# Products of probabilities and values split by heads into two column groups of the array, in a fused attention and feed-forward kernel

## The chip, the cores and the metric

The kernel runs on the 8 NeuronCores of one Trainium2 chip, four on each of two dies. The time is the device time of the slowest core in microseconds (us). Every core runs the same program on its own rows; they exchange nothing.

## What is computed

One transformer block on x of 2048 x 1024, all in fp32: a layer norm modulated by a small product, causal attention with 32 query heads on 8 key and value heads of 32 columns, an output projection, a gated residual, a second modulated layer norm, and a feed-forward part whose weights are 4-bit codes with scales and low-rank additions. What bears on the change is attention:

```python
scores = jnp.einsum('bhqd,bhkd->bhqk', q, k_h) / math.sqrt(HEAD_DIM)
scores = jnp.where(causal[None, None], jnp.finfo(scores.dtype).min, scores)
attn = jax.nn.softmax(scores, axis=-1)
ctx = jnp.einsum('bhqk,bhkd->bhqd', attn, v_h)
```

Four query heads share each key and value head, so there are 8 groups of 4 heads.

## The kernel before, in words

Each core owns two tiles of 128 query rows, one from the lower and one from the upper half of the sequence ("low" and "high"). It makes keys and values of all tokens itself (to about 290 us of the profile), stores them to DRAM, and reads them back by head group in the attention loop (to about 616 us). The output projection, the second layer norm and the feed-forward part follow. Units of 4-bit weights are decoded all along: ScalarE runs six chained activations on each (`line`, L606 to L625) and VectorE three further operations (`decode`, L827 to L855). The ends of the third (L855) release SyncE, which stores the decoded unit and loads codes and scales of a later one (`load_unit`, L378 to L398).

Each engine's order is written out by hand and the engines are tied by counting semaphores. SyncE issues nearly all DMAs in program order; ScalarE issues the row of maxima.

Per head group there are NS = 17 steps (`STEPS`, L167), one for each slot of 128 keys: "low" 0, "high" 0, seven "var" slots and "high" 1 to 8. A fixed slot (low or high) is seen by one of the two query tiles. A variable slot is seen by the low or the high tile, depending on the core: two masked copies of its keys bring the right queries to the scores, and two masked copies of its values bring the product to the right output rows. One iteration of the loop on TensorE (L1303 to L1312) does for step s:

- `scores` (L1262): keys times the 512 columns of queries (4 heads of 128 rows) into one of two PSUM banks; two matmuls for a variable slot (L1274), one for a fixed slot (L1277), four small ones more on the diagonal (L1280). The row of maxima is a 97th row of queries, and step 0 waits for it.
- `score_block` (L1228): at nine of the steps (`MAX_AT`, L173) a block of scores of the next group, from which VectorE takes row maxima (`row_max`, L987, with L998, L1000 and L1002).
- `values` (L1283 to L1296): the product of step s - 2 (`LAG`). ScalarE has made the probabilities in between (L782, one exponential of 128 x 512 per step).
- at step 13 `turn_max` (L1256): the maxima turned into a row, which VectorE copies (L1020) and ScalarE sends by DMA into the queries of the next group after the exponential of step 15 (`store_max`, L767 to L770).

The product in `values` has the values of the slot as weights and the 512 columns of probabilities as the moving operand. It accumulates over the steps in one PSUM bank `o` (128 rows, 512 columns). Rows 0 to 31 are the low tile's context, 32 to 63 its sums of probabilities, 64 to 95 and 96 to 127 the same for the high tile. A fixed slot's weights have 64 columns (`v_fix`: values and a column block of ones) and write 64 rows; a variable slot's have 128 (`v_var`: for each of the two masks the values and the mask). VectorE's `divide` (L1024 to L1049) turns the sums, takes reciprocals and writes the normalised context in eight multiplications (L1046); for groups 0 to 6 it runs in the next round, between the sixth and the seventh block maximum.

Values come with `load_values` (L494 to L505): one DMA for the fixed slots and one for each masked copy of the variable slots, in pieces of 128 bytes. At the start SyncE issues the values of group 0, waits for the keys of group 0, then issues the keys and queries of group 1 (`load_keys`, L481) and its values; later loads are issued two groups ahead. VectorE fills the constant parts of `v_fix` and `v_var` once (L980 to L985).

TensorE records two weight loads and two matmuls for one fp32 matmul, and one of each for the scores, which are in another 32-bit format.

Of the kernel before, what the change touches and what calls it, by code (L numbers as in the profile page):

```python
# [16 lines left out]
P = 128  # L17
# [5 lines left out]
HD = 32  # L23
NH = 32
NKV = 8
HPG = NH // NKV
DKV = NKV * HD
KC = DKV // P
OWN = 2 * P
# [11 lines left out]
DMA = 16  # L41
HALF = 512
# [116 lines left out]
NVAR = LOW - 1  # L159
NFIX = LOW + 1  # L160
HIGH_AT = LOW * P
VAR_AT = NFIX * P
KEYS = VAR_AT + 2 * NVAR * P
# [4 lines left out]
NS = len(STEPS)  # L168
# [9 lines left out]
PT_RING = 4  # L178
GROUP_BUFS = 3
# [13 lines left out]
GATE_AT = (NF // 2, NF // 2 + 2)  # L193


class Chain:


# [35 lines left out]
def adaln_block(nc, x_d, cos_d, sin_d, kones_d, vmask_d, bias_d, ident_d, tri_d, c_d, wmod_d, wkv_d, wq_d, wo_d, gcodes_d, ucodes_d,  # L234
                dcodes_d, gscale_d, uscale_d, dscale_d, lora_a_d, lora_b_d, dlora_a_d, dlora_at_d, dlora_b_d, out_d):
    outer = ExitStack()
    with outer:
        def sb(name, shape, dt=F32, on=outer):
            return on.enter_context(nc.sbuf_tensor(name + "_sb", shape, dt))

        def sem(name):
            return outer.enter_context(nc.semaphore(name))
# [3 lines left out]
        v_d = nc.dram_tensor("v_scratch", (NKV, P, VSLOTS, HD), F32).ap()  # L246
# [35 lines left out]
        with ExitStack() as st:  # L282

            ks, qs = zip(*((sb(f"ks{b}", [ROWS, KEYS], F32R, on=st), sb(f"qs{b}", [ROWS, 2, HPG, P], F32R, on=st)) for b in range(GROUP_BUFS)))
            assert KEYS + 2 * HPG * P <= 4 * D
            v_fix = [sb(f"v_fix{b}", [P, NFIX, 2 * HD], on=st) for b in range(GROUP_BUFS)]
            v_var = [sb(f"v_var{b}", [P, NVAR, 4 * HD], on=st) for b in range(GROUP_BUFS)]
            pt = [sb(f"pt{b}", [P, HALF], on=st) for b in range(PT_RING)]
            ctx_t = sb("ctx_t", [P, KD, OWN], on=st)
            wo = sb("wo", [P, KD, D], on=st)  # L290
        with ExitStack() as st:
            gu_ring = [sb(f"gu_ring{b}", [P, D], on=st) for b in range(2 * RING)]
            y_t = [sb(f"y_t{t}", [P, D], on=st) for t in range(2)]
            x1 = [sb(f"x1_{t}", [P, D], on=st) for t in range(2)]
            h2 = sb("h2", [P, KD, OWN], on=st)
            dlora_b = sb("dlora_b", [R, D], on=st)
            x3 = [sb(f"x3_{b}", [P, OWN], on=st) for b in range(3)]
            relu = [sb(f"relu{b}", [P, OWN], on=st) for b in range(2)]
            z = [sb(f"z{u}", [R, OWN], on=st) for u in range(3)]

            small = 2 * RING * D + 4 * D + KD * OWN + D + 8 * OWN
            sb("gap", [P, GROUP_BUFS * (KEYS + 2 * HPG * P + (NFIX + 2 * NVAR) * 2 * HD) + PT_RING * HALF - small], on=st)
            d_ring = [sb(f"d_ring{b}", [P, D], on=st) for b in range(D_RING)]
            lora_b = [sb(f"lora_b{b}", [R, 2, P], on=st) for b in range(RING)]
        outer.enter_context(nc.sbuf_tensor("room", [P, 122 * 256], F32))
# [28 lines left out]
        kq_in, v_in, row_in = ([sem(f"{n}{b}") for b in range(GROUP_BUFS)] for n in ("kq_in", "v_in", "row_in"))  # L334
# [19 lines left out]
        def v_stores_before(b):  # L354
            return sum(3 if i else 2 for i in range(b % 2, b, 2))
# [19 lines left out]
        with nc.Block() as block:  # L375
            @block.sync
            def _(sp):
# [116 lines left out]
                def load_values(g):  # L494
                    b = g % GROUP_BUFS
                    if g == 0:
                        for parity in range(2):
                            sp.wait_ge(v_out[parity], DMA * v_stores_before(NBLK + parity))
                    if g >= GROUP_BUFS:
                        sp.wait_ge(p_used, NS * (g - GROUP_BUFS + 1))  # L500
                    sp.dma_start(v_fix[b][:, :, 0:HD], v_d[g][:, 0:NFIX, :]).then_inc(v_in[b], DMA)
                    for m in range(2):
                        at = NFIX + m * NVAR
                        sp.dma_start(v_var[b][:, :, 2 * m * HD:(2 * m + 1) * HD], v_d[g][:, at:at + NVAR, :]).then_inc(v_in[b], DMA)


                for b in range(2):
# [9 lines left out]
                sp.wait_ge(first_over, 4)  # L517

                load_values(0)
                sp.wait_ge(kq_in[0], 9 * DMA)  # L520
                load_keys(1)
                load_values(1)
                for g in range(NKV):
                    if g == 0:

                        sp.wait_ge(row_in[0], DMA)
                    if g + 2 < NKV:
                        load_keys(g + 2)
                        load_values(g + 2)
                    sp.dma_start(wo[:, g, :], wo_d[:, g, :]).then_inc(wo_in, DMA)  # L530
                    for n in range(sent, units_of_group[g + 1] + UNIT_BUFS):
                        load_unit(n)
                        sent = n + 1
# [289 lines left out]
            def _(dve):  # L823
# [155 lines left out]
                dve.wait_ge(first_over, 4)  # L979
                for b in range(GROUP_BUFS):  # L980
                    dve.memset(v_fix[b][:, :, HD:2 * HD], 1.0)
                    for m in range(2):
                        last = dve.tensor_copy(v_var[b][:, :, (2 * m + 1) * HD:(2 * m + 2) * HD],
                                               vmask[:, m, :].unsqueeze(2).to_broadcast([P, NVAR, HD]))
                last.then_inc(v_set, 1)  # L985

# [37 lines left out]
                def divide(g):  # L1024

                    o = o_ps[g % 2]
                    dve.wait_ge(p_used, NS * (g + 1))
                    if g:
                        dve.wait_ge(o_copied, g)

                    chain.link(dve.transpose(turned[:], o))
                    for t in range(2):
                        sums = slice((2 * t + 1) * HD, (2 * t + 2) * HD)
                        last = dve.reciprocal(rec_col[sums, :], turned[sums, :].rearrange("p (b c) -> p b c", c=HD)[:, :, 0])
                    chain.link(last)
                    for t in range(2):
                        sums = slice((2 * t + 1) * HD, (2 * t + 2) * HD)
                        last = dve.transpose(rec[2 * t * HD:(2 * t + 1) * HD, :].rearrange("p (b c) -> p b c", c=HD),
                                             rec_col[sums, :].unsqueeze(2).to_broadcast([HD, HALF // HD, HD]))
                    last.then_inc(rec_step, 1)  # L1040
                    dve.wait_ge(rec_step, g + 1)
                    for t in range(2):
                        at = 2 * t * HD
                        for hh in range(HPG):
                            head = slice(hh * P, (hh + 1) * P)
                            last = dve.tensor_tensor(ctx_t[hh * HD:(hh + 1) * HD, g, t * P:(t + 1) * P], o[at:at + HD, head],  # L1046
                                                     rec[at:at + HD, head], ALU.mult)
                    last.then_inc(o_copied, 1)
# [37 lines left out]
                for i, f in enumerate(FEED):  # L1086
# [10 lines left out]
                    if i in GATE_AT:  # L1097
                        half = GATE_AT.index(i)
# [8 lines left out]
            def _(pe):  # L1107
# [175 lines left out]
                def values(g, s):  # L1283

                    kind, j = STEPS[s]
                    at, b, o = g * NS + s, g % GROUP_BUFS, o_ps[g % 2]
                    if s == 0:
                        pe.wait_ge(v_in[b], 3 * DMA * (g // GROUP_BUFS + 1))
                        if g >= 2:
                            pe.wait_ge(o_copied, g - 1)  # L1290
                    pe.wait_ge(p_ready, at + 1)
                    if kind == "var":
                        to, w = o, v_var[b][:, j, :]
                    else:
                        to, w = (o[0:2 * HD, :] if kind == "low" else o[2 * HD:4 * HD, :]), v_fix[b][:, j, :]
                    pe.matmul(to, w, pt[at % PT_RING][:], start=(s < 2), stop=(s == NS - 1), skip_group_check=True).then_inc(p_used, 1)  # L1296

                for j in range(NMAX):
                    score_block(0, j)
# [3 lines left out]
                for at in range(NKV * NS + LAG):  # L1303
                    g, s = divmod(at, NS)
# [13 lines left out]
                for t in range(2):  # L1318
                    for half in range(2):
                        for k in range(KD):  # L1320
                            if k == KD - 1:

                                pe.wait_ge(o_copied, NKV)
                            last = pe.matmul(y_ps[t][:, half, :], ctx_t[:, k, t * P:(t + 1) * P], wo[:, k, half * HALF:(half + 1) * HALF],  # L1324
                                             start=(k == 0), stop=(k == KD - 1))
                    last.then_inc(o_done, 1)
                for t in range(2):
                    pe.wait_ge(n2_ready, t + 1)
                    for k in range(KD):
                        last = pe.transpose(wide_ps[t][:, k, :], y_t[t][:, k * P:(k + 1) * P], ident[:])  # L1330
# [5 lines left out]
                for u in range(2):  # L1336
                    for k in range(KD):
                        last = pe.matmul(z_ps[:, u * OWN:(u + 1) * OWN], lora_a[:, u, k, :], h2[:, k, :], start=(k == 0), stop=(k == KD - 1))
# [54 lines left out]
                for t in range(2):  # L1393
                    for half in range(2):
                        last = pe.matmul(y_ps[t][:, half, :], z[2][:, t * P:(t + 1) * P], dlora_b[:, half * HALF:(half + 1) * HALF],
                                         start=False, stop=True)
# [88 lines left out]
```

## Time and profile before

| what | value |
|---|---|
| median of 3 runs | 972.16 us (967.32 to 973.5) |
| profiled execution | 968.73 us |
| span of its slowest core (core 3) | 966.9 us, mean granted TensorE clock 0.898 |
| spans of the other cores | 939.5 to 956.1 us, clock 0.904 to 0.917 |
| busy on core 3 | TensorE 820.9 us (85%), ScalarE 595.0 (62%), VectorE 527.1 (55%) |

The profiled execution's time is that of the whole launch; the span runs from the first to the last instruction of the core. The granted clock is a share of 2.4 GHz; the profile shows the levels 0.5 and 1.0. In the rows, PE is TensorE, PEld its weight loads, DVE VectorE, ACT ScalarE, SP SyncE and SPq its DMA queue. A row of a timeline or chain has a start and a length in us from the span's start; L1296 is line 1296 of the kernel, and a time in brackets is how long the engine sat idle before, with what ended it.

### The profile page before, as it was taken

How to read it: one execution, taken by the hardware profiler on the slowest of the kernel's cores; microseconds unless marked ns; L12 is line 12 of the kernel's file. 1: busy time of each engine (PE TensorE's matmuls, PEld its weight loads, DVE VectorE, ACT ScalarE, POOL GpSimd, SP SyncE). 2: the span in 40 equal slices, each digit the busy share in tenths (PEclk: the TensorE clock that was granted, in tenths of full speed). 3: DMA queues.
4: the chain of work that ended last, by engine and by line, in shares of the span. 5: the costliest groups of instructions: out<-in, count | busy, mean ns of one | idle time of the engine just before them, and what ended most of it. 6: DMA issues, size and time to landing. Idle time of an engine off the chain costs nothing.

```text
span 966.9 us, 8813 instructions; the slowest of 8 cores (939.5 to 966.9 us)
## 1 busy us (share of the span) xinstructions
PE 820.9 (85%) x3024; PEld 505.1 (52%) x3024; DVE 527.1 (55%) x770; ACT 595.0 (62%) x759; POOL 118.2 (12%) x103
## 2 busy tenths in 40 slices
PE   5571979887875699889899799977999999998997
PEld 3361868766754344335344253334666666565652
DVE  5421868888974338266474468364454544555412
ACT  1026417556823266375474557849999999999910
POOL 0000546666660000000000000000000000000000
PEclk9765999999995699799897899987999999999998
DMA  8987379999759963746637325347575766675301
GB/s 267 319 237 174 111 207 297 271 263 274 204 135 233 196 182 104 166 143 154 165 116 176 94 65 177 118 120 217 149 207 161 211 193 182 191 200 154 121 1 43
DMA packets 114525, 169.19 MB, mean 175 GB/s; under 512 B 56400, under 2 KB 79840, under 8 KB 113584
## 3 DMA queue, kind: packets, MB, share of 16 engines
q1 hardware_dynamic: 106576, 140.24, 54.5%
q10 hardware_dynamic: 7808, 28.35, 8.8%
q8 instruction: 24, 0.39, 0.2%
q14 instruction: 21, 0.17, 0.1%
q0 software_dynamic: 96, 0.04, 0.0%
HBM read 143.78 MB, written 24.77 MB: 174 GB/s over the span
## 4 chain that ended last, share of the span: by engine, by line
PE 37%; ACT 24%; DMA 14%; DVE 12%; issue 6%; SPq 4%; POOL 1%; ACTq 0%; DVEq 0%
ACT dec_sb L619 23%; PE ps L1296 9%; DMA wm_sb<-wmod_d 4%; DMA qs_sb<-mrow_sb 4%; PE ps L1363 4%; DMA xn_sb<-x_d 3%; PE ps L1274 3%; PE ps L1158 3%; PE ps L1324 3%; PE ps L1379 3%; PE ps L1247 2%; PE ps L1277 2%; PE ps L1186 2%; DMA cod_sb<-ucodes_d 2%; DVE ctx_t_sb L1046 1%
## 5 line engine op out<-in xcount | busy, mean ns | idle before, releaser
L619 ACT ACTIVATE dec_sb<-dec_sb,cuts_sb 128x1024 f32<-128x1024 f32 (+1 forms) x330 | 372.7, 1136 | 6.7
L1363 PE MATMUL ps<-h_sb,gu_ring_sb 128*128 128x256 f32 (+1 forms) x704 | 163.3, 385 | 2.9 <-ACT z_sb L809 2.9
L782 ACT ACTIVATE pt_sb<-ps 128x512 f32<-128x512 f32 x136 | 81.1, 597 | 134.6 <-PE ps L1274 55.8
L1363 PEld LDWEIGHTS ps<-h_sb,gu_ring_sb 128*128 128x128 f32 (+1 forms) x704 | 131.1, 189 | 38.7 <-issue 17.1
L590 POOL TENSOR_TENSOR wm_sb<-wm_sb 128x512 f32<-128x512 f32 x64 | 94.6, 1478 | 162.1 <-DVE wm_sb L870 157.3
L1296 PE MATMUL ps<-pt_sb,v_fix_sb 128*64 128x512 f32 x160 | 95.8, 686 | 0.0
L619 ACT ACTIVATE dec_sb<-cod_sb,cuts_sb 128x1024 f32<-128x1024 int32 (+1 forms) x66 | 74.2, 1127 | 29.7 <-DMA cod_sb<-ucodes_d 17.0
L835 DVE TENSOR_SCALAR cod_sb<-cod_sb 128x1024 f32<-128x1024 int32 (+1 forms) x66 | 46.0, 697 | 80.9 <-ACT dec_sb L619 80.6
L998 DVE TENSOR_REDUCE cand_sb<-ps 128x1 f32<-128x1024 f32 x32 | 39.1, 1221 | 93.4 <-PE ps L1241 93.2
L1379 PE MATMUL ps<-d_ring_sb,x_sb 128*128 128x512 f32 (+1 forms) x176 | 84.4, 623 | 0.0
L838 DVE SCALAR_TENSOR_TENSOR dec_sb<-cod_sb,dec_sb 128x1024 f32<-128x1024 f32 (+1 forms) x66 | 83.0, 1258 | 1.8
L1277 PE MATMUL ps<-qs_sb,ks_sb 97*128 97x512 f32 x80 | 49.4, 618 | 27.4 <-DMA qs_sb<-mrow_sb 27.4
L1186 PE MATMUL ps<-wkv_sb,h_sb 128*128 128x256 f32 x256 | 68.3, 410 | 0.8 <-ACT v_st_sb L668 0.8
L1171 PE MATMUL ps<-h_sb,wkv_sb 128*128 128x256 f32 x256 | 68.8, 412 | 0.0
L1146 PE MATMUL ps<-ident_sb,xn_sb 128*128 128x128 f32 x128 | 28.8, 317 | 40.3 <-ACT h_sb L643 40.1
L1000 DVE TENSOR_REDUCE var_max_sb<-ps 128x8 f32<-128x1024 f32 x32 | 39.1, 1223 | 38.0 <-PE ps L1247 38.0
L1095 DVE SCALAR_TENSOR_TENSOR x_sb<-relu_sb,ps 128x256 f32<-128x256 f32 (+1 forms) x22 | 9.2, 419 | 89.1 <-ACT relu_sb L817 89.1
L1296 PE MATMUL ps<-pt_sb,v_var_sb 128*128 128x512 f32 x112 | 57.2, 591 | 0.0
L1277 PEld LDWEIGHTS ps<-qs_sb,ks_sb 97*128 97x128 f32 x80 | 16.0, 200 | 78.1 <-issue 26.9
L1379 PEld LDWEIGHTS ps<-d_ring_sb,x_sb 128*128 128x128 f32 (+1 forms) x176 | 32.7, 196 | 43.2 <-issue 43.2
L1186 PEld LDWEIGHTS ps<-wkv_sb,h_sb 128*128 128x128 f32 x256 | 50.3, 207 | 7.6 <-ACT v_st_sb L668 0.9
L1171 PEld LDWEIGHTS ps<-h_sb,wkv_sb 128*128 128x128 f32 x256 | 50.3, 210 | 6.1
(132 smaller groups left out, 1005.2 us busy)
## 6 DMA issues: line engine op xcount, KB each, us to landing
wm_sb<-wmod_d ACTq DMA_DIRECT2D x42, 512.0 KB, 7.7
stash<-dec_sb SPq DMA_DIRECT2D x24, 512.0 KB, 3.0
scl_sb<-dscale_d SPq DMA_DIRECT2D x44, 256.0 KB, 5.7
cod_sb<-gcodes_d SPq DMA_DIRECT2D x21, 512.0 KB, 5.5
scl_sb<-gscale_d SPq DMA_DIRECT2D x42, 256.0 KB, 6.0
cod_sb<-ucodes_d SPq DMA_DIRECT2D x21, 512.0 KB, 4.5
scl_sb<-uscale_d SPq DMA_DIRECT2D x42, 256.0 KB, 5.7
cod_sb<-dcodes_d SPq DMA_DIRECT2D x21, 512.0 KB, 5.1
```

The costliest lines, as they stand in the source:

```text
L590: chain.link(pool.tensor_tensor(w[:, 0:n, :], w[:, 0:n, :], w[:, n:2 * n, :], ALU.add))
L619: ins = act.activation(dec[b][0:rows, 0:cols], source[0:rows, 0:cols], ACT.Prelu, scale=scale, bias=cuts[0:rows, i:i + 1], alpha=alpha)
L782: act.activation(pt[at % PT_RING][:], st_ps[at % 2], ACT.Exp, scale=SCALE).then_inc(p_ready, 1)
L835: dve.tensor_scalar(clamped, code, LEAST, MOST, ALU.max, ALU.min).then_inc(clamp_done, 1)
L838: STT(chained, clamped, CHAIN_ZERO, chained, ALU.add, ALU.subtract).then_inc(t_done, 1)
L998: ins = dve.reduce_max(cand[:, HPG + hh, LOW:LOW + 1], flat, AX_X)
L1171: last = pe.matmul(kq_ps[use % 2][:, part * OWN:(part + 1) * OWN], wkv[:, k, part * P:(part + 1) * P], h[b % 2][:, k, :], start=(k == 0), ...
L1186: last = pe.matmul(v_ps[:, t * DKV:(t + 1) * DKV], h[b % 2][:, k, t * P:(t + 1) * P], wkv[:, k, DKV:2 * DKV], start=(k == 0), stop=(k == K ...
L1277: last = pe.matmul(st_ps[at % 2], ks[b][:, j * P:(j + 1) * P], q[kind == "high"], start=True, stop=not diagonal)
L1296: pe.matmul(to, w, pt[at % PT_RING][:], start=(s < 2), stop=(s == NS - 1), skip_group_check=True).then_inc(p_used, 1)
L1363: last = pe.matmul(out, w[:, k * n:(k + 1) * n], h2[:, k, :], start=(k == 0), stop=False)
L1379: last = pe.matmul(y_ps[t][:, half, :], x3[i % 3][0:n, t * P:(t + 1) * P], d_ring[i % D_RING][0:n, half * HALF:(half + 1) * HALF], start=( ...
```

## The change

The four heads of a group are split in two pairs. For the first pair (columns 0 to 255 of `o`) the low tile's output stays in rows 0 to 63 and the high tile's in rows 64 to 127; for the second pair (columns 256 to 511) they change places (`upper`). Each product becomes two with 256 columns: for a fixed slot the same 64 weight columns twice, once to each half of the rows; for a variable slot 128 weight columns, with the masked copies in one order for the first pair and in the other for the second. For that `v_var` holds the first masked copy a second time, which is a third DMA per group and a third copy of the mask at the start. Only step 0's two products open the accumulation. `divide` reads each pair of heads from its rows.

```diff
+def upper(t, hh):
+    return (t + hh // 2) % 2
...
-            v_var = [sb(f"v_var{b}", [P, NVAR, 4 * HD], on=st) for b in range(GROUP_BUFS)]
+            v_var = [sb(f"v_var{b}", [P, NVAR, 6 * HD], on=st) for b in range(GROUP_BUFS)]
...
-                    for m in range(2):
+                    for part, m in enumerate((0, 1, 0)):
                         at = NFIX + m * NVAR
-                        sp.dma_start(v_var[b][:, :, 2 * m * HD:(2 * m + 1) * HD], v_d[g][:, at:at + NVAR, :]).then_inc(v_in[b], DMA)
+                        sp.dma_start(v_var[b][:, :, 2 * part * HD:(2 * part + 1) * HD], v_d[g][:, at:at + NVAR, :]).then_inc(v_in[b], DMA)
...
-                    for m in range(2):
-                        last = dve.tensor_copy(v_var[b][:, :, (2 * m + 1) * HD:(2 * m + 2) * HD],
+                    for part, m in enumerate((0, 1, 0)):
+                        last = dve.tensor_copy(v_var[b][:, :, (2 * part + 1) * HD:(2 * part + 2) * HD],
...
-                        at = 2 * t * HD
                         for hh in range(HPG):
-                            head = slice(hh * P, (hh + 1) * P)
+                            at, head = upper(t, hh) * 2 * HD, slice(hh * P, (hh + 1) * P)
...
-                        pe.wait_ge(v_in[b], 3 * DMA * (g // GROUP_BUFS + 1))
+                        pe.wait_ge(v_in[b], 4 * DMA * (g // GROUP_BUFS + 1))
...
-                    if kind == "var":
-                        to, w = o, v_var[b][:, j, :]
-                    else:
-                        to, w = (o[0:2 * HD, :] if kind == "low" else o[2 * HD:4 * HD, :]), v_fix[b][:, j, :]
-                    pe.matmul(to, w, pt[at % PT_RING][:], start=(s < 2), stop=(s == NS - 1), skip_group_check=True).then_inc(p_used, 1)
+                    for half in range(2):
+                        heads = slice(half * OWN, (half + 1) * OWN)
+                        if kind == "var":
+                            to, w = o[:, heads], v_var[b][:, j, 2 * half * HD:(2 * half + 4) * HD]
+                        else:
+                            row = 2 * HD * upper(kind == "high", 2 * half)
+                            to, w = o[row:row + 2 * HD, heads], v_fix[b][:, j, :]
+
+                        last = pe.matmul(to, w, pt[at % PT_RING][:, heads], start=(s == 0), stop=(s == NS - 1), skip_group_check=True)
+                    last.then_inc(p_used, 1)
```

(`OWN` is 256, `HD` 32, `NVAR` 7. The size of a spacer tile changes with `v_var`.)

## Rows read from the trace of the kernel before

**Rows 1.** Busy time by stretch: attention loop, ScalarE's stage; after ACT and POOL clock, DMA share, GB/s.

```profile
328.00:603.00 275.00, 246.18 (x770) 114.72 (x769) 160.72 (x237) 160.79 (x213) 0.00 (x0) 0.92 0.54 141
...
656.00:892.00 236.00, 226.42 (x830) 146.63 (x829) 111.26 (x122) 227.60 (x217) 0.00 (x0) 0.97 0.68 189
```

**Rows 2.** Line 1296 alone, its weight loads: ns minimum, median, maximum; first and last start.

```profile
L1296 PEld LDWEIGHTS ps<-pt_sb,v_fix_sb x160: 132/136/232, 328.7 to 615.3; 128*64 128x64 f32 x160
...
L1296 PEld LDWEIGHTS ps<-pt_sb,v_var_sb x112: 187/190/192, 333.9 to 604.6; 128*128 128x128 f32 x112
```

**Rows 3.** The chain in order of time, attention (313 to 617 us).

```profile
328.80 1.70 PE ps L1296 x2
...
352.31 4.72 DMA qs_sb<-mrow_sb
...
504.76 4.67 DMA qs_sb<-mrow_sb
...
517.88 1.90 PE ps L1296 x2
...
526.08 0.86 PE ps L1296 x2
...
538.31 1.81 PE ps L1296 x2
...
545.68 6.94 DMA qs_sb<-mrow_sb
...
613.58 2.72 PE ps L1296 x6
```

**Rows 4.** Timeline of TensorE's matmuls, steps 12 to 15 of group 4's round.

```profile
500.33 1.07 PE L1296 MATMUL ps<-pt_sb,v_fix_sb 128*64 128x512 f32 x2
501.33 0.51 PE L1277 MATMUL ps<-qs_sb,ks_sb 97*128 97x512 f32 x1
501.77 1.07 PE L1296 MATMUL ps<-pt_sb,v_fix_sb 128*64 128x512 f32 x2
...
504.21 0.51 PE L1277 MATMUL ps<-qs_sb,ks_sb 97*128 97x512 f32 x1
```

**Rows 5.** The chain in order of time, last stage (fp32 records of 512 and 256 columns).

```profile
906.72 3.63 PE ps L1379 x8
910.35 3.45 PE ps L1363 x16
```

**Rows 6.** Timeline of VectorE: second decodes of groups 0, 4 and 5, a sixth block maximum.

```profile
347.76 1.22 DVE L855 TENSOR_TENSOR dec_sb<-dec_sb,scl_sb 128x1024 f32<-128x1024 f32 x1
...
502.05 1.22 DVE L855 TENSOR_TENSOR dec_sb<-dec_sb,scl_sb 128x1024 f32<-128x1024 f32 x1
...
529.79 1.23 DVE L1000 TENSOR_REDUCE var_max_sb<-ps 128x8 f32<-128x1024 f32 x1 [1.98 <-PE ps L1247]
...
541.40 1.22 DVE L855 TENSOR_TENSOR dec_sb<-dec_sb,scl_sb 128x1024 f32<-128x1024 f32 x1
```

**Rows 7.** Timeline of ScalarE: exponentials late in a round and in group 7.

```profile
501.97 0.59 ACT L782 ACTIVATE pt_sb<-ps 128x512 f32<-128x512 f32 x1
...
503.49 0.59 ACT L782 ACTIVATE pt_sb<-ps 128x512 f32<-128x512 f32 x1
...
606.44 1.81 ACT L782 ACTIVATE pt_sb<-ps 128x512 f32<-128x512 f32 x3
```

**Rows 8.** SyncE's waits, 290 to 620 us: total, times, longest in us.

```profile
SPq L385 <- DVE dec_sb L855: 159.5, 16, 22.6
```

**Rows 9.** Timeline of SyncE's queue at the start of attention.

```profile
301.71 12.22 SPq L504 DMA_DIRECT2D v_var_sb<-v_scratch  x2
```

**Rows 10.** Timeline of TensorE: the first block of group 1.

```profile
324.46 1.22 PE L1241 MATMUL ps<-ks_sb,qs_sb 96*128 96x512 f32 x2 [8.30 <-DMA qs_sb<-qh_scratch]
```

**Rows 11.** DMA packets in a stretch of 2 us, 312 to 314.

```profile
DMA packets 1273, 0.24 MB, mean 120 GB/s; under 512 B 1247, under 2 KB 1253, under 8 KB 1273
```

**Rows 12.** Timeline of VectorE: the first block maximum.

```profile
291.85 1.22 DVE L998 TENSOR_REDUCE cand_sb<-ps 128x1 f32<-128x1024 f32 x1 [2.53 <-PE ps L1241]
```

More of the change, by code:

```diff
@@ L301, in adaln_block @@
             small = 2 * RING * D + 4 * D + KD * OWN + D + 8 * OWN
-            sb("gap", [P, GROUP_BUFS * (KEYS + 2 * HPG * P + (NFIX + 2 * NVAR) * 2 * HD) + PT_RING * HALF - small], on=st)
+            sb("gap", [P, GROUP_BUFS * (KEYS + 2 * HPG * P + (NFIX + 3 * NVAR) * 2 * HD) + PT_RING * HALF - small], on=st)
             d_ring = [sb(f"d_ring{b}", [P, D], on=st) for b in range(D_RING)]
```

## The prediction

> **What bounds the kernel now.** The table of busy time by stretch comes first [rows 1]: in the attention loop (328 to 603 us) TensorE is busy 246 of 275 us and ScalarE 161; from 656 to 892 us ScalarE is busy 228 of 236, at a fixed list of decoding instructions. So what attention saves on its own chain arrives at the end one for one. The view of line 1296 alone, the products of probabilities and values, splits it [rows 2]: 160 loads of 64 weight columns (80 products on fixed slots, two records each, high and low part of an fp32 weight) and 112 of 128 columns (56 products on variable slots).
>
> The chain inside attention, read in order of time, gives one round per head group [rows 3]: the row of maxima lands (504.76 + 4.67 = 509.4 us); TensorE runs steps 0 to 7, with four fixed products, the third at 517.88; VectorE takes over from the sixth block maximum; TensorE goes on from step 11 (538.31); the next row is asked for at 545.68 and lands 6.94 us later.
>
> **The price of one product.** In the timeline the score after a fixed product starts 1.00 us after the product's first record (500.33 to 501.33), and the step repeats every 1.44 us [rows 4]. On the chain the product of a variable slot takes 0.86 us (526.08 [rows 3]). So of a fixed product's 1.00 us 0.86 is streaming, 0.43 a record, and 0.14 is the array being emptied and the first load standing open around a 64-column product. That 0.14 stays, since the scores in between still have 128 columns.
>
> After the change a fixed product is four records of 256 columns: first half high, first half low, second half high, second half low, the halves in different column groups. A record of 256 columns costs half of one of 512: eight of 512 take 3.63 us, sixteen of 256 take 3.45 us on the chain of the last stage [rows 5], 0.45 and 0.216 us each. Without any overlap the four stream for 0.86 us again. No row of before shows two column groups side by side, so the gain lies between two ends: nothing (0), and both groups wholly side by side (0.43 us). I take the middle for a reason in the order of the records: in every timeline read they start in program order, and the first half's low part must follow its high part through the same columns. Only the third record can then run beside the second, and the fourth comes after the third: three lengths in place of four, 0.215 us saved of 1.00, or 21.5%. At the low clock the product takes 1.90 us (517.88 [rows 3]) and the same quarter of its streaming 0.43 us, 22.5%.
>
> The variable product becomes four records of 256 columns with 128 weight columns, 4 x 0.216 = 0.86 us as now: the sixteen in rows 5 have loads as wide, and those stay hidden. I charge 0. Were two loads of 0.19 us [rows 2] to stand open, the three products a round that lie on the chain would cost 3 x 0.38 x 7 = 8 us; rows 5 speak against it.
>
> **Which products count.** Only those on the chain. In the rounds of groups 1 to 6 these are first the last two of the group before and the first two of its own (steps 0 to 3): 24 products. VectorE stands idle 1.98 us for TensorE just before the sixth maximum [rows 6], so it starts earlier by what those four save, up to 1.98 us. Group 0 has two of this kind. In group 7, which has no blocks, the first four count, then exponentials run in a row (606.44 [rows 7]), the sign that ScalarE had fallen behind, and from there the last seven, to 613.58 + 2.72. That is 24 + 2 + 11 = 37 products. By the chain's rows, from 328.80 (1.70) to 613.58 (2.72 for three), they take 45.9 us: 21 take 1.00, the last three 2.72 together, eight at the low clock 1.90, and the other five 1.23 to 1.70, 7.0 in sum [rows 3]. At 21.5% that is 9.9 us.
>
> Then the four of steps 11 to 14, which come before the score of step 15. ScalarE asks for the row's transfer as soon as that score is done: 504.21 + 0.51 = 504.72, asked at 504.76 [rows 3, 4]. In groups 0 to 6 these are 28 products, 1.00 us each but for two of group 5 (1.81 at 538.31 and some 1.5): 29.3 us, of which 21.5% is 6.3. They count if the row lands as much earlier as it is asked for. The loads that VectorE's second decode starts run at that time, and might set the landing. Two rounds speak for the asking: in group 0 the decode ends at 347.76 + 1.22 = 348.98 and the row is asked for 3.3 us later, in group 4 at 503.27, 1.5 us before; after the asking they take 4.72 and 4.67 us [rows 3, 6]. One speaks against: 3.1 us after the decode of group 5 (541.40 + 1.22) the asking at 545.68 takes 6.94. I take the whole 6.3 and keep 0 as the other end. ScalarE itself allows it: its steps there are 1.52 us (501.97 to 503.49 [rows 7]), and TensorE, at 1.22 in place of 1.44, may run two steps ahead. The row of maxima is ready behind the decode, so the asking can come at most 1.5 us earlier.
>
> **What it costs.** Each group's values need a third load for the variable slots, 896 pieces of 128 bytes. In the rounds SyncE has room (it waits 159.5 us in all for decodes to end [rows 8]), and the values are used two rounds later: 0. At the start it has none. TensorE waits 8.30 us for group 1's queries and keys [rows 10]; their loads stand on SyncE behind group 0's values, whose two variable loads alone hold the queue 12.22 us [rows 9]. The 896 further pieces take 1.4 us at the rate of a stretch full of such pieces (1273 packets in 2 us [rows 11]); I take that. The upper end is a third issue as long as the mean of the two, 6.1 us, if SyncE's time and not the transfers sets the pace; the lower end is 0, if the pieces fit between those that are waiting anyway. Three additional copies of the mask on VectorE, 224 columns wide, lie in its 2.53 us of waiting before the first maximum; at that row's 1.22 us for 1024 columns they take 0.8 together [rows 12], and would cost it without that cover. TensorE's wait for the values of group 0 asks for one landing more; products and all later scores are queued behind it, but it comes 15 us after those loads are issued: 0, or 1.4 if they came last. The division on VectorE reads other partitions in the same eight instructions: 0.
>
> Sum: 9.9 + 6.3 - 1.4 = 14.8 us less. The profiled execution took 968.73 us, 1.8 us more than its span of 966.9, and would take 953.9. It lies 3.4 us below the median of the runs, 972.16; the forecast goes from the median: 957.4 us. What a measurement of this kernel can tell from no change is about 1%, 9.7 us.
>
> **Rivals.**
> *The row keeps its time.* The transfer of the maxima lands when the decode's loads let it, however early it is asked for; the 6.3 us go: 9.9 - 1.4 = 8.5, 963.7 us. For and against it stand the three rounds above.
>
> *Both groups wholly side by side.* If each column group had its own line of waiting records, 43% of the 45.9 us would go, 19.7, and up to 1.5 us of the asking in seven rounds, 10.4, less 1.4: 943.5. For it: nothing in the rows ties the two groups together. Against: records start in program order. The Trainium skill, TensorEngine Tiling (Array Packing), section Theoretical Speedup, states up to 2x for 64 columns, which is this rival's figure; no run here shows it yet.
>
> *No overlap.* The columns are used one group at a time and the change does not do what it says: four lengths stay four, and the start's 1.4 us remain: 973.6. For it: no two records stand side by side in any row. Against: the 0.14 us around 64-column products shows that the array is set up differently for them than for 128.
>
> *The second group is loaded late (the slower side).* Its place is between the second and the third record: if the second group's weights are not loaded until the first group's products have left the array, every product pays the emptying and the open load once more, 0.14 us instead of a saving. On 45.9 + 29.3 = 75.2 us of products that is 14%, 10.5 us, with the start 11.9: 984.1. The sign turns where a product saves less than 1.4 / 75.2 = 2% of its time. For it: the array is emptied already where the width changes. Against: a product's second load of 0.136 us [rows 2] runs while its first record streams, or its 1.00 us would be longer. The Trainium skill, TensorE: Matmul & The Clock Gate, section Part 3: Packing small matmuls, states that loads overlap matmuls in flight only when the row group differs, and all four records here use the same rows. By that rule the two further loads would both stand open, some 21 us and the start: 994. The trace's pairs do not agree with it, in one column group at least.
>
> **How the numbers follow.** Forecast (one record beside another, the row follows, 957.4 us, own range 952 to 962): 0.36. The row keeps its time: 0.19. Wholly side by side: 0.15. No overlap: 0.20. Loaded late: 0.10. The range of 944 to 976 takes in all but the last and half of the full overlap. Faster by over 1%: 0.15 for the full overlap, 0.32 of the forecast's 0.36, 0.07 of the row's 0.19: 0.54. Slower by over 1%: 0.07, most of the late loads. Within 1%: 0.39.
>
> **What would show it.** Right: on a fixed step at the full clock the next score starts some 0.79 us after the product's first record (0.57 if wholly side by side, 1.00 without overlap, 1.14 if loaded late), the third record starting right beside the second; variable products still 0.86 us; TensorE's first wait for group 1's keys near 9.7 us; the row of maxima asked for some 0.6 us after the decode's end in group 4, not 1.5, and landing 4.7 us after that. Wrong: rounds that keep their length with shorter products, because the landing or a lower granted clock takes the gain back.

## The result and the profile after

The change made the kernel slower: 994.7 us, the median of four runs (993.93 to 995.27), against 970.68 for the kernel before (now also four runs), a ratio of 1.0254 with a 95% interval of [1.0211, 1.0297]. The forecast was 957.4 us, with a range that ended at 976. Some executions of any kernel here take some per cent longer, with a die at a lower granted clock: times are medians of all runs, ratios compare the fast runs alone.

First the spans and granted clocks of the cores after; the slowest core is again core 3.

```profile
core: us from the first to the last instruction, mean granted TensorE clock
core 3: 993.1 us, clock 0.840
die 0 (median of its cores): 984.9 us, clock 0.841
die 1 (median of its cores): 977.2 us, clock 0.847
```

Before, core 3 stood at 0.898 and the dies at 0.913 and 0.914. All eight cores fell, so this belongs to the kernel and not to one die. The profile's row of the granted clock, one digit for each fortieth of the span in tenths of the full clock, shows where, before and then after:

```profile
PEclk9765999999995699799897899987999999999998
PEclk9765989988985677596676766897999999999998
```

Cut at the first and the last exponential of attention, busy time by stretch, before and then after:

```profile
316.20:613.60 297.40, 260.30 (x805) 121.09 (x806) 161.96 (x238) 168.92 (x225) 0.00 (x0) 0.90 0.56 144
613.60:966.90 353.30, 329.66 (x1138) 199.45 (x1138) 162.12 (x197) 287.18 (x291) 0.00 (x0) 0.95 0.54 152
```

```profile
core 3: us, PE busy (x) PEld busy (x) DVE busy (x) ACT busy (x) POOL busy (x), PEclk, DMA share, GB/s
0.00:317.70 317.70, 229.62 (x1082) 183.56 (x1082) 200.33 (x338) 138.43 (x243) 113.09 (x103) 0.84 0.82 229
317.70:641.60 323.90, 281.16 (x1072) 170.95 (x1073) 162.27 (x238) 171.26 (x225) 0.00 (x0) 0.70 0.54 135
641.60:993.10 351.50, 324.97 (x1145) 198.54 (x1144) 162.12 (x197) 287.25 (x291) 0.00 (x0) 0.97 0.56 153
```

The loss is in the attention loop alone: 323.9 us in place of 297.4, 26.5 more, while the span grew by 26.2. TensorE is busy 21 us longer there, with products that should be shorter, and waits 4.8 us longer for the rows of maxima (24.5 in place of 19.7). The numbers after POOL's are the granted clock, the share of the DMA engines' time and GB/s. With two levels, 1.00 and 0.50, a mean of 0.90 is (1 - 0.90) x 2 x 297.4 = 59 us at 1.2 GHz, and a mean of 0.70 is 194 us: 135 us more at the low clock.

Is the product itself shorter? This is the chain of waits of the kernel after, in order of time, through group 3's round (start, us, what):

```profile
440.74 6.20 DMA qs_sb<-mrow_sb
446.99 0.79 PE ps L1281
...
449.19 1.05 PE ps L1304 x4
...
453.86 1.15 PE ps L1278 x2
455.02 1.05 PE ps L1304 x4
...
462.12 1.62 PE ps L1304 x4
...
464.67 0.86 PE ps L1304 x4
...
478.32 1.05 PE ps L1304 x4
479.38 0.73 PE ps L1281
480.10 1.05 PE ps L1304 x4
```

and through the last steps of group 7, where the clock is full:

```profile
637.32 0.58 PE ps L1304 x4
637.90 0.43 PE ps L1281
638.34 0.58 PE ps L1304 x4
```

L1304 is the product (L1296 before). A fixed product, four records, takes 0.58 us at the full clock where it took 1.00, and 1.05 at the low clock where it took 1.90 [rows 3]: 0.42 and 0.85 less. Both column groups work wholly side by side. The timeline of TensorE shows it within one product: asked for the first 0.02 us it has two of the four records, and all four end 0.65 us after the first began.

```profile
641.54 0.44 PE L1304 MATMUL ps<-pt_sb,v_fix_sb 128*64 128x256 f32 x2
...
641.54 0.65 PE L1304 MATMUL ps<-pt_sb,v_fix_sb 128*64 128x256 f32 x4
```

A variable product still takes 0.86 (464.67). But in this round the products at 449, 455, 478 and 480 us run at the low clock. In steps 12 to 14 one repeats after 1.78 us (478.32 to 480.10); before, at the full clock, a step took 1.44 to 1.52 [rows 4, 7]. A product that is 0.42 us shorter stands in a step that is 0.26 us longer.

The low stretches around a wait for the row, before and after:

```profile
436.00:439.40 3.40, 3.40 (x8) 1.07 (x7) 1.23 (x1) 0.62 (x2) 0.00 (x0) 0.50 0.95 198
439.40:473.50 34.10, 30.15 (x105) 14.41 (x104) 20.83 (x32) 21.82 (x29) 0.00 (x0) 1.00 0.57 151
473.50:480.30 6.80, 6.80 (x14) 2.79 (x13) 2.54 (x3) 0.98 (x2) 0.00 (x0) 0.50 0.72 132
```

```profile
446.50:463.50 17.00, 16.51 (x49) 9.43 (x49) 6.74 (x7) 4.02 (x6) 0.00 (x0) 0.50 0.68 138
463.50:477.20 13.70, 12.21 (x64) 9.96 (x63) 10.83 (x19) 10.22 (x13) 0.00 (x0) 1.00 0.38 115
477.20:507.90 30.70, 28.48 (x87) 14.45 (x84) 11.96 (x16) 13.29 (x18) 0.00 (x0) 0.50 0.60 139
```

Before, the clock falls about when the row lands, after TensorE's wait, and is full again after 3.4 to 10.3 us; only one stretch of 3.4 us, from 538.40, lies in the late steps. After, it stays low for 17 us, through steps 0 to 4, and from 477 us on through the late steps, the next wait and steps 0 to 4 of the next round, 30.7 us. TensorE's records cover 16.51 of the 17.00 us: records that follow each other closely do not by themselves bring the full clock.

Counted from TensorE's first record after the wait (446.99 here), the clock is full again after 16.5 to 18.7 us in the rounds of groups 1 to 6 on this core, and after 3.8 to 11.8 us before the change. In four of the seven rounds after the change it falls in the late steps already, ahead of the wait, as at 477.20.

### The profile page after: what moved, and what is told of

Its sections match the earlier page's. It is cut to its first block, busy times and chain, and to the rows that moved or that the text cites. A ratio compares the mean times of both kernels' runs of the same rounds, so it can differ in the third digit from the quotient of the medians.

```text
span 993.1 us, 9368 instructions; the slowest of 8 cores (969.9 to 993.1 us)
## 1 busy us (share of the span) xinstructions
PE 835.7 (84%) x3296; PEld 553.0 (56%) x3296; DVE 524.7 (53%) x773; ACT 596.9 (60%) x759; POOL 113.1 (11%) x103
## 4 chain that ended last, share of the span: by engine, by line
PE 39%; ACT 25%; DMA 16%; DVE 10%; issue 6%; SPq 4%; ACTq 0%; DVEq 0%
ACT dec_sb L624 22%; PE ps L1304 9%; DMA xn_sb<-x_d 5%; DMA qs_sb<-mrow_sb 4%; PE ps L1278 4%; DMA wm_sb<-wmod_d 4%; PE ps L1372 3%; PE ps L1251 3%; PE ps L1333 3%; PE ps L1281 3%; PE ps L1190 2%; PE ps L1388 2%; PE ps L1245 2%; PE ps L1175 2%; DMA cod_sb<-ucodes_d 1%
## 5 line engine op out<-in xcount | busy, mean ns | idle before, releaser
L1372 PEld LDWEIGHTS ps<-h_sb,gu_ring_sb 128*128 128x128 f32 (+1 forms) x704 | 131.1, 189 | 40.0 <-issue 17.1
L595 POOL TENSOR_TENSOR wm_sb<-wm_sb 128x512 f32<-128x512 f32 x64 | 90.3, 1411 | 169.7 <-DVE wm_sb L875 163.0
L840 DVE TENSOR_SCALAR cod_sb<-cod_sb 128x1024 f32<-128x1024 int32 (+1 forms) x66 | 45.9, 696 | 80.4 <-ACT dec_sb L624 80.2
L1281 PE MATMUL ps<-qs_sb,ks_sb 97*128 97x512 f32 x80 | 52.5, 657 | 32.2 <-DMA qs_sb<-mrow_sb 31.7
L1304 PE MATMUL ps<-pt_sb,v_fix_sb 128*64 128x256 f32 x320 | 76.0, 570 | 0.0
L1304 PE MATMUL ps<-pt_sb,v_var_sb 128*128 128x256 f32 x224 | 64.1, 412 | 0.0
L1278 PE MATMUL ps<-qs_sb,ks_sb 97*128 97x512 f32 x112 | 58.4, 612 | 0.0
```

The costliest lines, as they stand in the source:

```text
L595: chain.link(pool.tensor_tensor(w[:, 0:n, :], w[:, 0:n, :], w[:, n:2 * n, :], ALU.add))
L840: dve.tensor_scalar(clamped, code, LEAST, MOST, ALU.max, ALU.min).then_inc(clamp_done, 1)
L1278: last = pe.matmul(st_ps[at % 2], ks[b][:, first:first + P], q[t], start=(t == 0), stop=(t == 1))
L1281: last = pe.matmul(st_ps[at % 2], ks[b][:, j * P:(j + 1) * P], q[kind == "high"], start=True, stop=not diagonal)
L1304: last = pe.matmul(to, w, pt[at % PT_RING][:, heads], start=(s == 0), stop=(s == NS - 1), skip_group_check=True)
L1372: last = pe.matmul(out, w[:, k * n:(k + 1) * n], h2[:, k, :], start=(k == 0), stop=False)
```

## The experiments

Three theories stood. *Idle*: the shorter products leave TensorE with less to stream, so the clock is granted later and lost sooner. *Form*: records of two column groups side by side make the chip grant the low clock. *Parts*: the split variable products, the further records and the third load cost the time. Ratios below are to the kernel before on the same chip.

**One column group** (`same_group`), the change without the overlap:

```diff
 def upper(t, hh):
-    return (t + hh // 2) % 2
+    return t
...
-to, w = o[:, heads], v_var[b][:, j, 2 * half * HD:(2 * half + 4) * HD]
+to, w = o[:, heads], v_var[b][:, j, 0:4 * HD]
...
-start=(s == 0)
+start=(s < 2 and half == 0)
```

> Both halves of a fixed product stay in one column group; four records of 256 columns per product, the split of the variable products and the third load of the variable slots all stay. Theory 'form' (records of two column groups side by side make the chip grant TensorE the low clock) and theory 'idle' (TensorE has less to do, so its clock falls) both expect the clock back at 0.90 to 0.92 and 968 to 975 us. Theory 'parts' (more records, the split variable products and the third load cost the time) expects 988 us or more, at a clock that need not rise.

Measured: 972.73 us, ratio 1.0015 [0.9988, 1.0043], cores at 0.904 to 0.918. A fixed product on its chain at the full clock:

```profile
579.21 1.01 PE ps L1304 x4
```

1.01 us against 0.58: the same four records, in one column group. *Parts* is out: further records, split variable products and third load together cost at most 0.4%. What is left is the overlap, by its form or by the idle time that it makes.

**Half the columns** (`half_columns`), from the kernel before:

```diff
-pe.matmul(to, w, pt[at % PT_RING][:], start=(s < 2), ...
+cols = slice(0, HALF if kind == "var" or s < 2 else OWN)
+pe.matmul(to[:, cols], w, pt[at % PT_RING][:, cols], start=(s < 2), ...
```

> The kernel before, with the products of the fixed slots from step 9 on over the first 256 of their 512 columns (the fixed keys of two of four heads are left out of the sums there): eight of ten fixed products have half their time, as in the change, but in one column group and with no record beside another. Theory 'idle' expects what the change showed: a mean clock near 0.84 and 985 to 1000 us. Theory 'form' expects a clock of 0.89 to 0.92 and 955 to 966 us.

Measured: 981.83 us, ratio 1.0088 [1.0049, 1.0128], cores at 0.851 to 0.886. Two products of its timeline and a low stretch with the full one behind it:

```profile
428.16 1.12 PE L1297 MATMUL ps<-pt_sb,v_fix_sb 128*64 128x256 f32 x2
...
429.92 1.12 PE L1297 MATMUL ps<-pt_sb,v_fix_sb 128*64 128x256 f32 x2
```

```profile
426.80:454.10 27.30, 23.46 (x50) 9.01 (x48) 8.89 (x13) 10.69 (x14) 0.00 (x0) 0.50 0.64 147
454.10:471.20 17.10, 15.58 (x62) 9.75 (x62) 13.76 (x22) 11.99 (x16) 0.00 (x0) 1.00 0.33 92
```

No record lies beside another here, yet 27.3 us go by at 0.50, and a kernel with less to compute is slower. *Form* expected 955 to 966 us and falls. The time is below the 985 that *idle* expected. A likely reason, not tested, is that two of the ten products keep their length, and both stand among the four behind the wait.

**Doubled** (`doubled`), the change with each fixed product's four records issued twice:

```diff
+for again in range(1 if kind == "var" else 2):
     for half in range(2):
...
-start=(s == 0)
+start=(s == 0 and again == 0)
```

> The change, with the four records of each fixed product issued twice (the fixed keys count double in the sums): a fixed product takes TensorE as long as before (0.86 us of streaming at the full clock), but side by side all the time. Theory 'idle' expects the clock back at 0.90 or more and 968 to 978 us. Theory 'form' expects the clock to stay at 0.84 or lower and 1000 us or more.

Measured: 975.78 us, ratio 1.0050 [1.0017, 1.0084], cores at 0.904 to 0.918. A fixed product on its chain at the full clock:

```profile
439.87 1.01 PE ps L1304 x8
```

Eight records in 1.01 us: the form is the same, side by side throughout, and a product takes as long as before the change. With twice the records the kernel gains back four fifths of the loss, and the clock is that of before.

**Filler** (`fill_after`), the change with records that add zero to the sums:

```diff
+FILL_AT = {11: 2, 12: 2, 13: 2, 14: 2, 15: 2, 16: 12}
...
+def fill(g, n):
+    for _ in range(n):
+        pe.matmul(o_ps[g % 2]..., zero_bf[:], ident_bf[:]...to_broadcast([P, HPG, P]), start=False, stop=False, ...)
...
                         values(*divmod(at - LAG, NS))
+                    if g + 1 < NKV and s in FILL_AT:
+                        fill(g, FILL_AT[s])
```

> The change, with records that add zero (zero bf16 weights of 128 columns, 512 columns): two after the products of steps 11 to 15 and twelve ahead of the wait for the next row of maxima. Theory 'idle' expects the low clock of steps 11 to 16 and of the next steps 0 to 3 to go: clock above 0.90, 950 to 970 us. Theory 'form' expects the low clock to come at the products anyway, in steps 0 to 3 above all: clock below 0.87 and 985 us or more.

Measured: 954.58 us, ratio 0.9808 [0.9770, 0.9846], cores at 0.910 to 0.925. With 22 useless records a round the change is faster than both kernels.

**The filler in the kernel before** (`fill_before`), the same lines there, for what the filler is worth by itself:

> The kernel before, with the same records that add zero as in the change with filler (two after the products of steps 11 to 15, twelve ahead of the wait for the row). Theory 'idle' in its full form (the change saves as side by side, and only the low clock hid it) expects the filler alone to gain some 3 to 8 us by the low clock around the wait, and to lose some 2 us in steps 11 to 15, which have hardly any idle time here: 962 to 972 us, above the change with filler by 8 us or more. If the filler alone is what gained (theory 'filler'), this kernel comes as far down as the change with filler did: 950 to 958 us.

Measured: 970.27 us, ratio 0.9956 [0.9923, 0.9990]. So the filler alone gives 0.4%, and the split under it another 1.5% (0.9808 / 0.9956, on two chips).

**Which place** (`fill_late` has `FILL_AT = {11: 2, 12: 2, 13: 2, 14: 2, 15: 2}`, `fill_wait` has `{16: 12}`, `fill_early` has `{0: 2, 1: 2, 2: 2, 3: 2}`):

> The change, with only the two records that add zero after the products of steps 11 to 15. If the low clock begins with the idle time of the late steps, most of the loss goes: 960 to 975 us, a clock of 0.88 to 0.91. If it begins with the wait for the row, little goes: 985 us or more, a clock below 0.86.

Measured: 991.57 us, ratio 1.0172 [1.0101, 1.0242]. The stretches around one wait, core 5:

```profile
422.30:446.20 23.90, 18.68 (x100) 12.05 (x99) 13.79 (x25) 17.51 (x23) 0.00 (x0) 1.00 0.50 141
446.20:463.30 17.10, 16.41 (x49) 9.34 (x49) 6.65 (x7) 4.03 (x6) 0.00 (x0) 0.50 0.69 137
```

The late steps now run at the full clock up to the wait, and 17.1 us after it are low all the same. The time is the one expected if the wait loses the clock; the cores' clocks, 0.858 to 0.886, lie at and above the "below 0.86" of that reading.

> The change, with only the twelve records that add zero ahead of the wait for the row of maxima. If the low clock begins with the wait, most of the loss goes: 955 to 970 us, a clock of 0.88 to 0.91, and steps 0 to 4 at the full clock. If it begins in the late steps, these stay at the low clock in several rounds: 975 us or more.

Measured: 955.99 us, ratio 0.9815 [0.9744, 0.9886]. Twelve records ahead of the wait do nearly all that the 22 did, though some rounds still lose the clock about step 11 (on core 2 for 10.3 us from 472.50).

> The change, with two records that add zero after each of the four products of iterations 0 to 3 of a round, and none elsewhere: the wait for the row and the late steps stay as idle as in the change. If what TensorE streams right after the wait decides how soon the full clock comes back, the low stretch after the wait shrinks from 14 to 20 us to 3 to 7 us as before the change, and the time falls to 965 to 978 us. If the idle time of wait and late steps decides alone, the stretch stays long: 988 us or more.

Measured: 965.23 us, ratio 0.9908 [0.9858, 0.9957]. The wait is as idle as in the change (4.68 us ahead of 440.00; 4.46 ahead of 446.99 in the change). These are the low stretches at two waits, with the full one between them, and one that began in the late steps; then TensorE's first record after the first of the waits and after the last (chain):

```profile
437.90:444.80 6.90, 4.80 (x17) 2.52 (x18) 1.23 (x1) 0.71 (x2) 0.00 (x0) 0.51 1.03 222
444.80:475.50 30.70, 25.70 (x134) 16.87 (x133) 20.23 (x31) 21.26 (x28) 0.00 (x0) 1.00 0.55 138
475.50:482.30 6.80, 4.70 (x17) 2.42 (x17) 1.23 (x1) 0.60 (x2) 0.00 (x0) 0.50 1.05 210
540.30:560.80 20.50, 17.04 (x58) 7.17 (x56) 5.80 (x9) 9.47 (x12) 0.00 (x0) 0.50 0.39 103
```

```profile
440.00 0.79 PE ps L1283
...
554.37 0.79 PE ps L1283
```

6.9 us in place of 17 where the clock fell at the wait. In three of the seven rounds of this core it still fell in the late steps, and those stretches last 17.0 to 27.3 us. But counted from TensorE's first record after the wait, the full clock is back after 4.1 to 6.5 us in the rounds of groups 1 to 6 (4.8 from 440.00, 6.4 from 554.37), in place of 16.5 to 18.7. Group 7's round has no filler, and there it takes 11.5 us (10.1 in the change).

Both halves of the mechanism are thus shown. The wait for the row loses the clock, in both kernels, and in the change the thinner late steps can lose it sooner; what TensorE streams in steps 0 to 3 decides how soon it is back, and the shorter products stream too little for that.

**A fuller filler** (`fill_more`), also after step 10 and ahead of the two long waits of group 0:

```diff
+FILL_AT = {10: 4, 11: 2, 12: 2, 13: 2, 14: 2, 15: 2, 16: 16}
...
+fill(0, 18, start=True)
 for at in range(NKV * NS + LAG):
...
         scores(g, s)
+    if at == 0:
+        fill(0, 18, start=True)
```

> The change with filler in four further places: four records after step 10, sixteen in place of twelve ahead of the wait for the row, eighteen ahead of the first group's row, and eighteen ahead of the wait for the second group's keys. Theory 'idle' expects the first round and the two that were still hit at step 11 to rise to the full clock: 940 to 950 us. If the fillers themselves stand in the way, 955 us or more.

Measured: 947.89 us, ratio 0.9692 [0.9621, 0.9763], the fastest of all. Attention as a whole by stretch (the profiled execution took 956.2 us), and two fixed products of a round's start on its chain:

```profile
315.40:602.10 286.70, 270.91 (x1300) 164.41 (x1300) 161.05 (x238) 168.97 (x226) 0.00 (x0) 0.92 0.63 153
```

```profile
398.03 0.58 PE ps L1306 x4
...
400.05 0.58 PE ps L1306 x4
```

Attention takes 286.7 us, 10.7 less than before the change and 37 less than after it. The waits of groups 6 and 7 still have low stretches behind them, 17.1 and 10.2 us long.

> The kernel before with the filler of the fullest version (also after step 10, sixteen ahead of the row, eighteen each ahead of the first row and of the second group's keys). If the split is worth its own saving once the clock is held (by the steps: about 0.42 us on each of the products on the chain), this stays 12 us or more above the change with the same filler (947.9 us): 960 to 968 us. If filler alone brings the gain: 945 to 955 us.

Measured: 974.53 us, ratio 0.9975 [0.9943, 1.0007]. Here the same filler gains nothing that can be told from no change. Beside it the split is worth 2.8% (0.9692 / 0.9975, on two chips). My range of 960 to 968 was too low: I had given the filler a gain of its own, which it has not here.

> The change with the fullest filler, and twenty-two records in place of sixteen ahead of the wait for the row: 4.7 us at the full clock, as long as the transfer takes in the better rounds. If the rounds that still fell to the low clock after a long wait are what is left, 938 to 946 us; if the filler now stands in the way of the row in the rounds where it lands early, 948 us or more.

This one has `16: 22`. Measured: 952.5 us, ratio 0.9750 [0.9680, 0.9820], which can't be told from `fill_more`; more filler ahead of the row brought nothing further that these runs could show. It ran on the chip of `fill_more_before`, 22 us below it: with nearly the same filler in both, the split is worth 2.3% there (0.9750 / 0.9975).

## Why the prediction was wrong, point by point

*The price of one product: missed, on the small side.* I gave the fixed product 0.215 us, "three lengths in place of four", because I took the four records to start in that order (first half high, first half low, second half high, second half low) and let only the third run beside the second. It saves 0.42 us at the full clock (1.00 to 0.58) and 0.85 at the low one. They start two at a time (641.54), so that order is what was wrong in this term: the two column groups run beside each other from the first record on. The rival "both groups wholly side by side", to which I gave 0.15, has the mechanism right. The Trainium skill, TensorEngine Tiling (Array Packing), section Theoretical Speedup, states up to 2x for 64 columns; of the 0.86 us that I counted as streaming half went, which agrees.

*The second group loaded late: wrong.* 0.58 us leaves no room for an emptying and an open load between the halves. The Trainium skill, TensorE: Matmul & The Clock Gate, section Part 3: Packing small matmuls, states that loads overlap matmuls in flight only when the row group differs; the four records here use the same rows and don't bear it out. That the 994 us I worked out from that rule are near the measured time is a coincidence: `same_group`, with as many loads, is back at 972.73.

*The clock: the step that failed, and decided the sign.* "By the chain's rows ... they take 45.9 us: 21 take 1.00 ... eight at the low clock 1.90". Every duration, mine and each rival's, was taken at the clock that the kernel before had in that place, as if the clock were a property of the place. It depends on what TensorE does there. I had rows 1 with the loop at 0.92 and the products at the low clock in rows 3, nearly all of them in the first steps after a wait (517.88; 538.31 is the exception), and priced no rival in which a shorter product leaves the clock low for longer. "A lower granted clock takes the gain back" stood in the last paragraph without a place, a price or a chance. Measured, it is 135 us more at the low clock and 26.5 us more in attention, from both ends of the round: clock lost at the wait or ahead of it, and back 16.5 to 18.7 us after it.

The Trainium skill, TensorE: Matmul & The Clock Gate, section HAM oscillation — how this bites in real kernels, describes a loop whose every pass begins at the low clock because TensorE waits for a DMA between bursts. The trace agrees as to the wait (446.50: 0.50, after a wait for the row). It also shows the other half: 16.51 busy us of 17.00 at 0.50.

*The request of the row (6.3 us): right at the full clock, lost at the low one.* The chain and VectorE's second decode (L860, L855 before), late in the rounds of groups 3 and 4:

```profile
479.84 1.22 DVE L860 TENSOR_TENSOR dec_sb<-dec_sb,scl_sb 128x1024 f32<-128x1024 f32 x1
...
483.71 5.42 DMA qs_sb<-mrow_sb
...
523.08 1.21 DVE L860 TENSOR_TENSOR dec_sb<-dec_sb,scl_sb 128x1024 f32<-128x1024 f32 x1
...
524.77 5.70 DMA qs_sb<-mrow_sb
```

In group 4's round the late steps run at the full clock, and the row is asked for 0.48 us after the decode's end (524.29), where I had expected some 0.6 and the kernel before had 1.5; in group 0's, also at the full clock, it is 1.9 in place of 3.3. In group 3's they run at the low clock, and it is 2.65 us. So the four products gave 1.0 to 1.5 us where the clock held, and at the low clock, as in the rounds of groups 1, 3 and 6, the row is asked for 1.0 to 1.2 us later than before the change. Whether the row lands earlier when it is asked for earlier stays open: in group 4's round it took 5.70 us in place of 4.67 and landed 6.2 us after the decode's end, as before, which is what the rival "the row keeps its time" says, but it is one round.

*The costs: right or too high.* Variable products: 0 charged, 0.86 us as before. Third load: 1.4 us charged, with a longer wait for group 1's keys as its sign. That wait is unchanged, 8.3 us as in [rows 10] (engine, line, released by: total, times, longest):

```profile
PE ps L1245 <- DMA qs_sb<-qh_scratch: 8.3, 1, 8.3
```

`same_group` bounds all of these costs together: -0.1% to 0.4%. The rival "no overlap", 973.6 us, is that kernel: 972.73.

*How the numbers follow.* With 0.07 on slower, most of it for the late loads, the forecast was too sure. For full overlap at an unchanged clock I had 943.5 us. The version of the change that holds the clock best reaches 947.89, but by another sum: hardly any gain in the late steps, where the filler takes the time that the products leave (the row is asked for 1.4 us after the decode's end in group 2's round, before the change 1.5 in most rounds), and a gain from stretches behind the waits that were low before the change.

## What to carry to other kernels

Where the clock is low in part of a loop, price a shortened TensorE step at both levels, and ask whether what is left still brings the full clock back after the loop's wait: look at the granted clock in the stretch right behind the wait, not at the busy share. To test it, double the shortened work: here the kernel got faster and its clock came back. Useless records while TensorE waits for a transfer can then be the missing part of the change, and they have to be tried on the kernel before as well, to know what they are worth alone.

## What the runs showed of the hardware that was not expected

Products of 64 columns in two column groups, on the same rows, ran wholly side by side: 0.58 us against 1.01 for the same records in one group.

Doing the fixed products twice was 2% faster than doing them once (1.0050 against 1.0254), and leaving part of them out made the kernel before 0.9% slower, by the granted clock.

TensorE stayed at 1.2 GHz through 17 us in which records covered 97% of the time. Two further records of zeros after each of four products brought the full clock back 4.1 to 6.5 us after TensorE's start behind the wait, in place of 16.5 to 18.7. What the chip counts as activity these runs don't settle: they show only that shorter and longer work of the same kind fall on different sides.
